# A decoder layer's expert stage: the last down-projection matmul reads 64 rows instead of 128, and the zero padding behind the other 64 goes

## Chip, cores and metric

The kernel runs on one core of a Trainium2 chip. The metric is the device time of one execution in microseconds (us), lower is better. TensorE (PE) is shown in the profile as two rows, its matmuls (PE) and its weight loads (PEld); DVE is VectorE, ACT is ScalarE, POOL is GpSimd, SP is SyncE.

## What is computed

One pre-norm decoder layer on x of shape (4, 512, 512), in fp32: self-attention in a window, cross-attention over a context, and a mixture of experts. The change touches the experts alone. Cut down, the reference does there, with E = 64 experts, capacity CAP = 256 tokens, hidden size I = 192, width d = 512:

```python
xe = jnp.zeros((E, CAP, d), x.dtype).at[se, pos].set(xf[tok], mode='drop')
h = jax.nn.silu(jnp.einsum('ecd,edi->eci', xe, gate_proj)) * jnp.einsum('ecd,edi->eci', xe, up_proj)
ye = jnp.einsum('eci,eid->ecd', h, down_proj)
contrib = jnp.where(valid[:, None], ye[se, posc], 0.0) * flat_w[order][:, None]
out = jnp.zeros((m, d), x.dtype).at[tok].add(contrib)
```

## The kernel before

The stages follow one another: self-attention (`sa_` tiles), cross-attention (`xa_`), routing (`ro_`), and the experts (`ex_` tiles, `ew_` for the weights as loaded). Each engine runs a program of its own, and semaphores tie them.

**Split precision.** A product of fp32 matrices is made of matmuls in a reduced format (F32R). Each operand is split into a high part (a copy, rounded) and a low part (the operand less its high part); `product` issues high x high, high x low and low x high into one PSUM bank. In the experts `wh`/`wl` are the parts of the gate and up weights, `xh`/`xl` of the tokens, `dh`/`dl` of the down weights and `hh`/`hl` of the hidden activations.

**The experts, one step of `loop` for each of the 64.** POOL gathers the tokens of the expert two ahead by indirect DMA (`gather`) and adds results of the expert two behind to DRAM (`add`). ACT and DVE split the next expert's weights. PE does `up(e)` (36 matmuls of 256 columns into `ba` and `bb`), then `turn(e + 1)` (8 transposes of the next tokens into `bx`), then `down(e - 1)`. The order on PE is fixed by the program; SP loads weights four experts ahead (`RING`).

**The down-projection.** I = 192 is 128 + R, with R = 64. The token slots of an expert are two halves, j = 0 and 1, each with a PSUM bank `by[j]`. For each half PE issues five matmuls, each with 128 columns of weights (the tokens of the half) and 512 moving columns: three for the first 128 rows of the hidden size, through `product` (L72 to L74), and two for the last R rows:

```python
pe.matmul(by[j][:], hh[:, i, 1, at], dh[:, i, 1], start=False, stop=False)
pe.matmul(by[j][:], hl[:, i, 1, at], dh[:, i, 1], start=False, stop=True).then_inc(s_dn, 1)
```

The layout packs the last R rows twice: in `dh[:, i, 1]` rows 0 to 63 hold the high part of the down weights and rows 64 to 127 their low part; in `hh[:, i, 1]` both halves hold the same high part of the activations. So the first of the two (L1699) gives high x high and high x low at once, over 128 rows. In `hl[:, i, 1]` rows 0 to 63 hold the low part of the activations and rows 64 to 127 hold zeros, written once by POOL before its first gather. So L1700 gives low x high over rows 0 to 63 and adds nothing over rows 64 to 127. PE waits for that fill (`s_zero`) before its first transpose.

**Where else PE uses part of its array.** Cross-attention's `scores` (L1115) issues matmuls over 64 rows in pairs, one on rows 0 to 63 and one on rows 64 to 127; `values` (L1127) uses 17 columns of the array, four matmuls side by side; `turn_out` (L1135) transposes on the whole array. Self-attention's scores (L568) use 96 rows.

Of the kernel before, what the change touches and what calls it, by code (L numbers as in the profile page):

```python
# [5 lines left out]
F32 = mybir.dt.float32  # L6
# [62 lines left out]
def product(pe, out, hi_l, lo_l, hi_r, lo_r, chunks, part=None, stop=True):  # L69

    for c in part or range(chunks):
        pe.matmul(out, hi_l(c), hi_r(c), start=(c == 0), stop=False)  # L72
        pe.matmul(out, hi_l(c), lo_r(c), start=False, stop=False)  # L73
        last = pe.matmul(out, lo_l(c), hi_r(c), start=False, stop=(stop and c == chunks - 1))  # L74
    return last
# [1336 lines left out]
def experts(nc, ident, token, target, xn3, weights_of, odd_sum, out):  # L1412

    R = I - P
# [3 lines left out]
    with ExitStack() as ctx:  # L1418
        m = Phase(nc, ctx, "ex")
# [3 lines left out]
        dh = m.sb("dh", [P, 2, 2, D], F32R)  # L1423
# [7 lines left out]
        hl = m.sb("hl", [P, 2, 2, CAP], F32R)  # L1431
# [8 lines left out]
        by = [m.ps(f"by{i}", [P, D]) for i in range(2)]  # L1440
# [2 lines left out]
        st_y = [m.sem(f"st_y{k}") for k in range(RING)]  # L1443
        ld_sum = [m.sem(f"ld_sum{i}") for i in range(PIECES)]
        s_sum = [m.sem(f"sum{i}") for i in range(PIECES)]
        st_out, s_zero = m.sem("st_out"), m.sem("zero")
        counters = []

        def counter(name):
            counters.append(m.sem(name))  # L1450
            return counters[-1]

        s_wh, s_wl, s_dh, s_dl, s_xT, s_xh, s_xl, s_gu = [counter(n) for n in "wh wl dh dl xT xh xl gu".split()]
        s_sg, s_h, s_hh, s_hl, s_dn, s_yA, s_yD = [counter(n) for n in "sg h hh hl dn yA yD".split()]

        with nc.Block() as block:  # L1456
            @block.sync
            def _(sp):
                for c in counters:
                    sp.sem_inc(c, START)  # L1460

        def wait(eng, sem, count):

            if not isinstance(count, int) or count > 0:
                eng.wait_ge(sem, START + count)
# [3 lines left out]
        def loop(eng, first, step, last):  # L1469

            first()
            for e in range(RING + 1):
                step(e, e % RING, e // RING)
            with eng.Fori(1, ROUNDS) as r:
                for k in range(1, RING + 1):
                    step(RING * r + k, k % RING, r + k // RING)
            for e in range(RING * ROUNDS + 1, E):
                step(e, e % RING, e // RING)
            last()
# [28 lines left out]
        @block.gpsimd  # L1508
        def _(pool):
            def gather(e):  # L1510
                if e >= RING:
                    pool.wait_ge(s_yA, START + e - RING + 1)
                    pool.wait_ge(s_yD, START + e - RING + 1)
                for j in range(CT):
                    at = CT * e + j
                    pool.indirect_dma_start(out=xg[:, e % RING, j, :], out_offset=None, in_=xn3,  # L1516
                                            in_offset=bass.IndirectOffsetOnAxis(token[:, at:at + 1], 0))\
                        .then_inc(ld_g[e % RING], 16)

            def add(e):  # L1520
                pool.wait_ge(s_yA, START + e + 1)
                pool.wait_ge(s_yD, START + e + 1)
                if e > 1:
                    pool.wait_ge(st_y[(e - 2) % RING], 16 * CT * ((e - 2) // RING + 1))
                for j in range(CT):
                    at = CT * e + j
                    pool.indirect_dma_start(out=odd_sum if e % 2 else out, out_offset=bass.IndirectOffsetOnAxis(target[:, at:at + 1], 0),  # L1527
                                            in_=y[:, e % RING, j, :], in_offset=None, bounds_check=NT * P - 1,
                                            oob_is_err=False, compute_op=ALU.add)\
                        .then_inc(st_y[e % RING], 16)  # L1530

            pool.memset(hl[R:2 * R, :, 1].bitcast(F32), 0.0).then_inc(s_zero, 1)
            gather(0)
            gather(1)
            for e in range(E):
                if e + 2 < E:
                    gather(e + 2)
                if e >= 2:
                    add(e - 2)
            add(E - 2)  # L1540
            add(E - 1)
# [128 lines left out]
        @block.tensor  # L1670
        def _(pe):
            def turn(e, k, r):
                pe.wait_ge(ld_g[k], 16 * CT * (r + 1))
                for j in range(CT):
                    wait(pe, s_xl, CT * e + j - 1)
                    for c in range(C):
                        last = pe.transpose(bx[j][:, c, :], xg[:, k, j, c * P:(c + 1) * P], ident[:])  # L1677
                    last.then_inc(s_xT, 1)

            def up(e, i):  # L1680
                pe.wait_ge(s_wl, START + 2 * e + 2)
                pe.wait_ge(s_xl, START + CT * e + CT)
                wait(pe, s_h, 2 * e - 2)
                for n, out in enumerate((ba[i][:, 0], ba[i][:, 1], bb[i][:])):
                    last = product(pe, out, lambda c: wh[:, i, c, n], lambda c: wl[:, i, c, n], lambda c: xh[:, i, c],
                                   lambda c: xl[:, i, c], C)
                last.then_inc(s_gu, 1)

            def down(e, i):
                pe.wait_ge(s_dl, START + 2 * e + 2)  # L1690
                pe.wait_ge(s_hh, START + 3 * e + 3)
                pe.wait_ge(s_hl, START + 2 * e + 2)
                for j in range(CT):
                    wait(pe, (s_yA, s_yD)[j], e)
                    at = slice(j * P, (j + 1) * P)
                    product(pe, by[j][:], lambda c: hh[:, i, 0, at], lambda c: hl[:, i, 0, at], lambda c: dh[:, i, 0],
                            lambda c: dl[:, i], 1, stop=False)

                    pe.matmul(by[j][:], hh[:, i, 1, at], dh[:, i, 1], start=False, stop=False)  # L1699
                    pe.matmul(by[j][:], hl[:, i, 1, at], dh[:, i, 1], start=False, stop=True).then_inc(s_dn, 1)  # L1700

            def first():
                pe.wait_ge(s_zero, 1)
                turn(0, 0, 0)

            def step(e, k, r):
                i = k % 2
                up(e, i)
                if not isinstance(e, int) or e < E - 1:
                    turn(e + 1, (k + 1) % RING, r + (k + 1) // RING)  # L1710
                if not isinstance(e, int) or e > 0:
                    down(e - 1, 1 - i)

            loop(pe, first, step, lambda: down(E - 1, 1))


def decoder_layer(nc, consts, x, context, w_qkv, w_out, b_out, wq, wk, wv, w_router, w_gate, w_up, w_down, out):
# [7 lines left out]
    with ExitStack() as ctx:  # L1725
        ident, logits = [ctx.enter_context(nc.sbuf_tensor(*a)) for a in (("ident", [P, P], F32), ("logits", [P, NT, E], F32))]
        with nc.sbuf_tensor("stage", [P, 3 * C * D], F32) as stage, nc.semaphore("ld_wq") as ld_q, \
                nc.semaphore("ld_wk") as ld_k, nc.semaphore("ld_wv") as ld_v:
            w_w = (ld_q, ld_k, ld_v)

            def prefetch(sp):
                for i, w in enumerate((wq, wk, wv)):
                    sp.dma_start(stage[:, i * C * D:(i + 1) * C * D].rearrange("p (c d) -> p c d", c=C),
                                 w.rearrange("(c p) d -> p c d", p=P)).then_inc(w_w[i], 16)

            self_attention(nc, consts, ident, prefetch, tiles(x), w_qkv, w_out, b_out, x1)
            cross_attention(nc, ident, stage, w_w, tiles(context), w_router, x1, x2, xn3, logits)
            with nc.Block() as block:
                @block.sync
                def _(sp):  # L1740
                    for s in w_w:
                        sp.sem_clear(s)
        token, target = [ctx.enter_context(nc.sbuf_tensor(*a)) for a in (
            ("token", [P, E * CT], I32), ("target", [P, E * CT], I32))]
        weights_of = ExpertWeights(nc, ctx, w_gate, w_up, w_down)
        odd_sum = nc.dram_tensor("odd_sum", (NT * P, D), F32).ap()
        route(nc, consts, logits, token, target, xn3, weights_of, odd_sum)
        experts(nc, ident, token, target, xn3.rearrange("n p d -> (n p) d"), weights_of, odd_sum, rows)
# [49 lines left out]
```

## Time and profile before

| | |
|---|---|
| median of 3 runs | 1790.92 us (1788.41 to 1794.43) |
| profiled execution | 1788.41 us, of which the span of the trace is 1786.3 us |
| PE busy (matmuls) | 1482.8 us, 83% of the span |
| PE busy (weight loads) | 1126.6 us, 63% |
| DVE, ACT, POOL busy | 63%, 59%, 34% |
| mean granted TensorE clock | 0.916 of full |

The span is the time from the first to the last instruction; 2.1 us of the execution lie around it. An engine's busy time is summed over its instructions' records, overlaps counted once. The start of a matmul is recorded and its end is modelled, so matmuls that follow each other closely overlap in the records; the pitch from start to start, or from end to end, is what a matmul costs in a dense stream.

### The profile page before, as it was taken

Reading aid. Unit: us, or ns where it says so; the run is one execution under the profiler, and the core shown is the slowest. Engines: PE = TensorE matmul, PEld = TensorE weight load, DVE = VectorE, ACT = ScalarE, POOL = GpSimd, SP = SyncE. Lnnn points to the kernel's source line nnn. Section 1 sums busy time; section 2 is a strip of 40 time slices with the busy share of each in tenths; the row PEclk is TensorE's granted clock in tenths of the full one; section 3 lists DMA queues with packets and bytes.
Section 4 is the critical chain, followed back from the end, with each engine's and each line's share of the span. In section 5 each row is a group of like instructions: output and inputs, shape, how many; then the busy total and the mean of one; then the engine's idle time right before and its main releaser. Section 6 shows DMA issues by size and latency. Waiting matters only on the chain. (4 is left out here: it accounts for less than half of the span.)

```text
span 1786.3 us, 30313 instructions
## 1 busy us (share of the span) xinstructions
PE 1482.8 (83%) x10066; PEld 1126.6 (63%) x10066; DVE 1117.9 (63%) x2039; ACT 1049.8 (59%) x2046; POOL 606.5 (34%) x432
## 2 busy tenths in 40 slices
PE   3989888988858888798897988435999999999990
PEld 2777677777747327425633832325899999999980
DVE  4667676667637326524813642677788888888872
ACT  3555554555525783694585578013677777777760
POOL 2444343444410000000000000021477777777760
PEclk9999999999989999898989989555999999999995
DMA  5000000000010002002002000522799999999978
GB/s 210 1 19 19 19 19 25 12 25 13 13 62 1 1 22 74 1 1 95 1 1 93 2 1 1 177 90 67 214 300 292 300 299 298 295 299 287 301 158 304
DMA packets 84771, 197.03 MB, mean 110 GB/s; under 512 B 13689, under 2 KB 13945, under 8 KB 83136
## 3 DMA queue, kind: packets, MB, share of 16 engines
q1 hardware_dynamic: 55424, 126.32, 20.0%
q0 software_dynamic: 28672, 68.33, 17.1%
q8 instruction: 71, 1.16, 0.3%
q10 hardware_dynamic: 576, 0.98, 0.2%
q14 instruction: 28, 0.23, 0.0%
HBM read 143.53 MB, written 55.05 MB: 111 GB/s over the span
## 5 line engine op out<-in xcount | busy, mean ns | idle before, releaser
L893 ACT ACTIVATE stage<-xa_ring 128x1024 f32<-128x1024 f32 x256 | 239.0, 1041 | 23.5 <-PE xa_ring L1115 23.5
L273 POOL TENSOR_TENSOR sa_prob<-sa_prob,sa_rinv 128x1024 f32<-128x1024 f32 x64 | 121.2, 1894 | 243.3 <-DVE sa_rinv L436 243.3
L1516 POOL DMA_INDIRECT ex_xg<-xn,token x128 | 172.1, 1344 | 82.8 <-issue 63.3
L793 POOL TENSOR_TENSOR xa_ve<-xa_mv,xa_eps 128x4 f32<-128x4 f32 x8 | 1.6, 199 | 583.5 <-DVE xa_mv L915 583.5
L331 ACT ACTIVATE sa_prob<-sa_sc_ps,sa_nmax 128x256 f32<-128x256 f32 x256 | 117.8, 472 | 110.3 <-DVE sa_nmax L423 110.3
L1127 PE MATMUL xa_out<-stage,xa_v 128*17 128x512 f32 x1024 | 140.2, 620 | 21.5 <-ACT stage L893 13.1
L72 PE MATMUL ex_ba<-ex_xh,ex_wh 128*128 128x256 f32 x512 | 150.7, 294 | 3.7 <-DVE ex_xl L1625 3.7
L74 PE MATMUL ex_ba<-ex_xh,ex_wl 128*128 128x256 f32 x512 | 145.8, 285 | 0.0
L73 PE MATMUL ex_ba<-ex_xl,ex_wh 128*128 128x256 f32 x512 | 145.7, 285 | 0.0
L1612 DVE TENSOR_TENSOR ex_wl<-ew_raw,ex_wh 128x1024 fp32r<-128x1024 f32 (+1 forms) x128 | 116.9, 955 | 35.9 <-ACT ex_wh L1555 35.9
L1031 DVE COPY xa_oT<-xa_out 128x512 f32<-128x512 f32 x32 | 22.1, 692 | 165.4 <-PE xa_out L1127 165.4
L423 DVE TENSOR_REDUCE sa_nmax<-sa_sc_ps 128x2 f32<-128x512 f32 x128 | 83.1, 687 | 65.2 <-PE sa_sc_ps L568 65.0
L1527 POOL DMA_INDIRECT out_dram<-ex_y,target x64 | 103.0, 1610 | 23.1 <-issue 23.1
L72 PEld LDWEIGHTS ex_ba<-ex_xh,ex_wh 128*128 128x128 f32 x512 | 98.6, 193 | 19.4 <-issue 19.4
L1527 POOL DMA_INDIRECT odd_sum<-ex_y,target x64 | 102.7, 1605 | 22.5 <-issue 18.9
L1555 ACT ACTIVATE ex_wh<-ew_raw 128x1024 fp32r<-128x1024 f32 (+1 forms) x128 | 100.2, 831 | 7.8 <-PEq L1456 7.8
L1115 PE MATMUL xa_ring<-xa_qT,xa_kT 64*128 64x512 f32 x512 | 99.0, 465 | 5.2 <-DVE xa_qT L974 2.9
L1115 PEld LDWEIGHTS xa_ring<-xa_qT,xa_kT 64*128 64x128 f32 x512 | 40.8, 195 | 97.7 <-issue 93.4
L1104 PE MATMUL xa_ring<-ident,xa_stack 128*128 128x128 f32 x512 | 75.0, 288 | 33.0 <-DVE xa_stack L966 11.8
L73 PEld LDWEIGHTS ex_ba<-ex_xl,ex_wh 128*128 128x128 f32 x512 | 99.0, 193 | 0.0
L74 PEld LDWEIGHTS ex_ba<-ex_xh,ex_wl 128*128 128x128 f32 x512 | 98.9, 193 | 0.0
L1104 PEld LDWEIGHTS xa_ring<-ident,xa_stack 128*128 128x128 f32 x512 | 60.9, 148 | 51.4 <-issue 24.5
(223 smaller groups left out, 4308.5 us busy)
## 6 DMA issues: line engine op xcount, KB each, us to landing
ew_raw<-in_L_ffn_gate_proj_dram SPq DMA_DIRECT2D x64, 384.0 KB, 5.7
ew_raw<-in_L_ffn_up_proj_dram SPq DMA_DIRECT2D x64, 384.0 KB, 7.6
ew_rawd<-in_L_ffn_down_proj_dram SPq DMA_DIRECT2D x64, 256.0 KB, 5.0
ew_rawd<-in_L_ffn_down_proj_dram SPq DMA_DIRECT2D x64, 128.0 KB, 6.6
sa_x<-in_x_dram SPq DMA_DIRECT2D x16, 256.0 KB, 2.6
x<-sa_x SPq DMA_DIRECT2D x16, 256.0 KB, 2.0
stage<-in_ctx_dram SPq DMA_DIRECT2D x16, 256.0 KB, 3.4
stage<-x SPq DMA_DIRECT2D x16, 256.0 KB, 4.3
```

The costliest lines, as they stand in the source:

```text
L72: pe.matmul(out, hi_l(c), hi_r(c), start=(c == 0), stop=False)
L73: pe.matmul(out, hi_l(c), lo_r(c), start=False, stop=False)
L74: last = pe.matmul(out, lo_l(c), hi_r(c), start=False, stop=(stop and c == chunks - 1))
L273: pool.tensor_tensor(prob[:, 4 * g:4 * g + 4, :], prob[:, 4 * g:4 * g + 4, :], rinv[:, 4 * g:4 * g + 4].unsqueeze(2).to_broadcast([P, 4, 2 ...
L331: act.activation(prob[:, h, :], sc_ps[p][:, i, :], ACT.Exp, bias=nmax[:, h:h + 1], accum_out=rsum[:, h:h + 1]).then_inc(s_ex[p], 1)
L893: act.activation(prob[:, u // 2 % 2, 2 * (u % 2):2 * (u % 2) + 2, :], ring[u % 3][:], ACT.Exp, scale=D2 ** -0.5).then_inc(s_ex[u % 3], 1)
L1104: last = pe.transpose(turn_banks[q % 2][:, a, :], stack[:, 2 * (4 * q + a):2 * (4 * q + a) + 2, :].bitcast(F32) .rearrange("p h w -> p (h ...
L1115: last = pe.matmul(ring[u % 3][:, i, :], kT[half, pair, kt * P:(kt + 1) * P], qT[half, pair, :], start=True, stop=True)
L1127: last = pe.matmul(out_ps[32 * i:32 * i + D2 + 1, :], v[:, kt, 4 * g + i, :], prob[:, w % 2, i, :], start=(kt == 0), stop=(kt == T - 1))
L1516: pool.indirect_dma_start(out=xg[:, e % RING, j, :], out_offset=None, in_=xn3, in_offset=bass.IndirectOffsetOnAxis(token[:, at:at + 1], 0))\
L1527: pool.indirect_dma_start(out=odd_sum if e % 2 else out, out_offset=bass.IndirectOffsetOnAxis(target[:, at:at + 1], 0), in_=y[:, e % RING, ...
L1612: dve.tensor_tensor(lo, src, hi.bitcast(F32), ALU.subtract).then_inc(s_wl, 1)
```

## The change

The last matmul of each half reads only rows 0 to 63 of both operands. The zero fill of the other rows, its semaphore and the wait for it go.

```diff
-        st_out, s_zero = m.sem("st_out"), m.sem("zero")
+        st_out = m.sem("st_out")
...
-            pool.memset(hl[R:2 * R, :, 1].bitcast(F32), 0.0).then_inc(s_zero, 1)
             gather(0)
             gather(1)
...
                     pe.matmul(by[j][:], hh[:, i, 1, at], dh[:, i, 1], start=False, stop=False)
-                    pe.matmul(by[j][:], hl[:, i, 1, at], dh[:, i, 1], start=False, stop=True).then_inc(s_dn, 1)
+                    pe.matmul(by[j][:], hl[0:R, i, 1, at], dh[0:R, i, 1], start=False, stop=True).then_inc(s_dn, 1)
...
             def first():
-                pe.wait_ge(s_zero, 1)
                 turn(0, 0, 0)
```

## Rows read from the trace of the kernel before

**Rows 1.** By stage: PE, PEld, DVE, ACT, POOL busy us; PEclk, DMA share, GB/s.

```profile
0.00:594.00 594.00, 488.68 (x3600) 390.21 (x3600) 378.83 (x660) 298.17 (x798) 208.16 (x158) 0.95 0.10 33
...
1282.00:1740.00 458.00, 456.64 (x3248) 420.93 (x3247) 394.13 (x661) 355.60 (x722) 354.81 (x239) 1.00 1.03 284
```

**Rows 2.** Who waited for whom, 1282 us to the end: total us, times, longest.

```profile
PE ex_by L72 <- ACT ex_y L1583: 1.4, 1, 1.4
```

**Rows 3.** Chain that ended last, one step of the experts: start, us, what.

```profile
1401.44 0.87 PE ex_bx L1677 x8
...
1403.24 0.23 PE ex_by L1700
...
1409.01 0.22 PE ex_bx L1677 x2
```

**Rows 4.** Timeline of PE's matmuls, a down-projection: start, us.

```profile
1403.31 0.40 PE L72 MATMUL ex_by<-ex_dh,ex_hh 128*128 128x512 f32 x1
...
1404.22 0.39 PE L1700 MATMUL ex_by<-ex_dh,ex_hl 128*128 128x512 f32 x1
1404.46 0.36 PE L72 MATMUL ex_ba<-ex_xh,ex_wh 128*128 128x256 f32 x1
1404.65 0.28 PE L73 MATMUL ex_ba<-ex_xl,ex_wh 128*128 128x256 f32 x1
```

**Rows 5.** Timeline of the weight loads in that stretch.

```profile
1403.08 0.19 PEld L72 LDWEIGHTS ex_by<-ex_dh,ex_hh 128*128 128x128 f32 x1
...
1404.00 0.19 PEld L1700 LDWEIGHTS ex_by<-ex_dh,ex_hl 128*128 128x128 f32 x1
1404.43 0.19 PEld L72 LDWEIGHTS ex_ba<-ex_xh,ex_wh 128*128 128x128 f32 x1 [0.24 <-issue]
```

**Rows 6.** Timeline of matmuls, cross-attention: whole array, then 64 rows.

```profile
1061.18 0.27 PE L1135 MATMUL xa_b<-ident,xa_oT 128*128 128x128 f32 x1
1061.38 0.50 PE L1115 MATMUL xa_ring<-xa_qT,xa_kT 64*128 64x512 f32 x2
```

**Rows 7.** The weight loads at that place.

```profile
1061.38 0.30 PEld L1115 LDWEIGHTS xa_ring<-xa_qT,xa_kT 64*128 64x128 f32 x4 [0.17 <-issue]
```

**Rows 8.** Timeline of matmuls, experts: the same widths, whole array throughout.

```profile
1401.93 0.38 PE L1677 MATMUL ex_bx<-ident,ex_xg 128*128 128x128 f32 x2
1402.07 0.47 PE L72 MATMUL ex_by<-ex_dh,ex_hh 128*128 128x512 f32 x1
```

**Rows 9.** Timeline, cross-attention: 64 rows, then 128 rows.

```profile
1061.72 0.40 PE L1115 MATMUL xa_ring<-xa_qT,xa_kT 64*128 64x512 f32 x2
...
1062.04 0.13 PEld L1127 LDWEIGHTS xa_out<-stage,xa_v 128*17 128x17 f32 x8 [0.36 <-issue]
1062.05 0.62 PE L1127 MATMUL xa_out<-stage,xa_v 128*17 128x512 f32 x4
```

**Rows 10.** Timeline of matmuls, self-attention: 96 rows, then 128 rows.

```profile
51.01 0.59 PE L568 MATMUL sa_sc_ps<-sa_kT,sa_qT 96*128 96x256 f32 x2
51.44 0.27 PE L538 MATMUL sa_tn_ps<-ident,sa_prob 128*128 128x128 f32 x1
```

**Rows 11.** Chain that ended last, where the experts begin.

```profile
1239.59 0.52 POOL ex_hl L1532
1240.11 0.35 issue
1240.46 1.20 POOL ex_xg L1516
...
1241.96 5.01 DMA ex_xg<-xn,token
...
1247.11 1.95 PE ex_bx L1677 x8
```

**Rows 12.** Timeline of PE's matmuls, between the last two down-projections.

```profile
1736.28 0.39 PE L1700 MATMUL ex_by<-ex_dh,ex_hl 128*128 128x512 f32 x1
1738.03 0.47 PE L72 MATMUL ex_by<-ex_dh,ex_hh 128*128 128x512 f32 x1 [1.36 <-ACT ex_y L1583]
```

## Prediction

> **What bounds the kernel now.** I read the busy time by stage first. In the experts' steady stretch PE is busy 456.6 of 458 us and the granted clock is 1.00, the upper of its two levels (2.4 GHz); DVE is busy 394 us, ACT 356, POOL 355 [rows 1]. Then the list of waits: PE's matmuls wait there for another engine once, 1.4 us in all, although the DMA share is as full as PE [rows 2, 1]. Then the chain that ended last, because a busy PE is not yet a dense one: from one group of transposes to the next lie 1409.01 - 1401.44 = 7.57 us, the chain is PE piece upon piece, and L1700 holds 0.23 us of it [rows 3]. So an expert costs what its matmuls cost on PE, and what the change does to the pitch of PE's stream is paid 64 times, with nothing to hide it. The profile's 1788.41 us are 2.5 us below the median of 1790.92; I sum against 1788.4 and put the 2.5 back at the end.
>
> **The memset and its wait.** The fill takes 0.52 us on POOL, and the first gather starts 0.87 us after it began (1240.46 - 1239.59); the first gather's DMA releases PE's first transpose, and all of it is on the chain [rows 11]. PE's wait for the semaphore is satisfied long before the gathered tokens land at 1247, so its removal gives nothing. Removing the fill: at most -0.87 us if the gather moves up by all of it, 0 if the landing is set by something else. I take -0.9.
>
> **The 64-row matmul by itself.** It appears 128 times, two per expert. It streams the same 512 columns. Cross-attention has this form, 64 rows by 128 columns with 512 moving: its record is 0.40 us for a pair once the weights are there, against 0.39 us for L1700 now [rows 9, 4]. The pair overlaps because its members sit on different halves of the array; here there is one matmul alone, and the next one needs all rows. So halving the rows saves 0.
>
> **The change of form ahead of it.** L1700 now follows L1699 at the dense pitch because its weights are loaded while L1699 streams: the load of the second L1700 starts at 1404.00, 0.22 us before its matmul [rows 4, 5]. What happens when the row form changes is to be seen where cross-attention goes from whole-array transposes to 64-row matmuls. The last transpose starts at 1061.18 and ends at 1061.45; the load of the 64-row weights starts only at 1061.38, and the matmuls at the same 1061.38, with 0.50 us instead of 0.40 [rows 6, 7, 9]. Their end is 1061.88, so end to end 0.43 us. The same widths with no change of form, 128 columns and then 512, are in the experts: 1401.93 + 0.38 = 1402.31, then 1402.07 + 0.47 = 1402.54, that is 0.23 us [rows 8]. The difference is 0.20 us: about 0.10 in which the array runs empty before the load may start, and about 0.10 of load that no matmul covers. The other way is there too: after 64-row matmuls that start at 1061.72, the load for 128 rows starts at 1062.04, 0.32 us later, against a pitch of 0.23 [rows 9, 3]: 0.09 us of empty array again (that load is 17 columns wide, so its uncovered part is small).
>
> The Trainium skill says the same of the first part (TensorEngine Tiling (Array Packing), Key Properties): changing the tiling mode, not merely the tile, drains TensorE. By that rule this change pays at each switch, by the trace it does so too, and the trace has the price.
>
> **The sum.** Per expert PE's order is: half 0 (four whole-array, one 64-row), half 1 (the same), then the next `up`. That makes four switches where there were none:
> - into L1700, twice: 2 x 0.20 = 0.40 us.
> - out of half 0's L1700 into half 1's L72, whose load is now done ahead, 0.23 us before its matmul [rows 4, 5]: 0.20 us.
> - out of half 1's L1700 into `up`. Here part is paid already: the load of L72 starts at 1404.43, only 0.03 us before its matmul, whose record is 0.36 against 0.28 us [rows 4, 5]. The start goes from 1404.46 - 1404.22 = 0.24 us after L1700's to 0.32, +0.08, and the uncovered load from 0.08 to 0.10, +0.02: 0.10 us.
>
> Together 0.70 us, a step of 8.27 us instead of 7.57. Experts 0 to 61 are followed by an `up` on the path: 62 x 0.70 = 43.4 us. Expert 62's down-projection is followed by 1738.03 - 1736.28 = 1.75 us in which PE waits for ACT and the last activations, which its 0.6 us more do not reach [rows 12]: 0. Expert 63's has three switches on the path to the end: 0.6. With the fill: 43.4 + 0.6 - 0.9 = +43.1 us, 1831.5 us in the profiled execution's terms, 1834 beside the median.
>
> Bounds of a switch: below, 0.09 us, the empty array alone, if the load can be done ahead after all; above, 0.20 at all four. That is 62 x 0.36 + 0.27 - 0.9 = +21.7 us and 62 x 0.80 + 0.6 - 0.9 = +49.3 us. I take the 0.20, since rows 6 and 7 are this very switch in this very form. The other engines cover nothing and get more slack: DVE is busy 394 of 458 us and its work per expert does not grow. Nor does a longer step start a collision: SP's weight loads and POOL's gathers are released once per expert, and less often now.
>
> **Rivals.**
> - *The load hides, only the drain is paid.* In the trace every load after a change of form is the first of a group that waits on a semaphore, while L1700's load waits on none, so it might be taken ahead. Against it: half 1's L72 waits on a semaphore too, and where the form stays its load is taken ahead all the same, at 1403.08 for a matmul at 1403.31 [rows 4, 5]; the load at 1061.38 is not [rows 7]. Cost +21.7 us: 1812 to 1813. The Trainium skill (TensorE: Matmul & The Clock Gate, step 1 of Part 2) says that loads are pulled ahead of running matmuls when they go to the background weight buffer; taken alone that rule would make this case the true one, and rows 6 and 7 speak against it.
> - *No switch at all.* Self-attention's 96-row matmuls are followed by 128-row ones with no gap: 51.01 + 0.59 = 51.60, then 51.44 + 0.27 = 51.71, that is 0.11 us for 128 columns [rows 10]. If a lone 64-row matmul were put on the array like those, only the fill is left: 1790. Against it: the members of L1115's pair run within one record of 0.40 us, which needs both to hold a half of the array each, also the one on rows 0 to 63, the form used here [rows 9].
> - *Faster.* If a lone 64-row matmul streamed in the time that each of a pair has for itself, half of 0.23 us, and nothing was paid for the switch, 128 x 0.115 = 14.7 us would go, with the fill 15.6: 1775. Against it: the record is 0.40 us, not half. It decides from a pitch under 0.19 us after L1700 (5.4 us over 128).
> - *The clock falls as well.* The experts run at 1.00, self-attention with its gaps at 0.95 on average [rows 1]. If the new gaps brought the experts to 0.95, 5% of some 485 us is another 24 us: 1858. Against it: PE would still be in its stream over nine tenths of each step, 7.57 of 8.27 us.
>
> **How the numbers follow.** This measurement can tell about 0.3% (5.4 us) from no change. The forecast, both parts of the switch paid, 0.72, for about 1834 us. Load hidden, 0.12. No switch, 0.08, which is within 0.3%. Faster, 0.03. Clock as well, 0.05. Slower: 0.72 + 0.12 + 0.05 = 0.89; same 0.08; faster 0.03. The range 1810 to 1842 holds the first two cases with their bounds (1812 and 1840) and leaves out the rest, 0.16.
>
> **What would show it.** In the changed profile: L1700 as 64*128, its load starting no earlier than some 0.07 us before L1699's record ends and its matmul at the same moment with about 0.49 us; half 1's L72 at about 0.49 instead of 0.40; 0.6 us of weight-load idle per expert where there was 0.24; a period of 8.27 us from one group of transposes to the next; the clock still 1.00. The first gather 0.87 us earlier against the stage's begin. Wrong I am if the load of L1700 still starts 0.22 us before its matmul (load hidden), or the chain still has 0.23 us for it and 7.57 for the step (no switch).

## The result, and the profile after

The changed kernel takes 1835.59 us (median of 4 runs, 1833.61 to 1843.49), the kernel before 1789.66 us (4 runs, 1786.74 to 1794.43). The ratio of the runs is 1.0265, with a 95% interval of 1.0232 to 1.0299 (the two medians alone give 1.0257): slower, and inside the predicted range of 1810 to 1842 with 1834 as its value. The profiled executions are 1788.41 and 1835.34 us, with spans of 1786.3 and 1833.4 us: 47.1 us to explain.

One step of the experts, in the chain that ended last of the changed kernel (start, us, what). Code lines are one less than before from the memset on, so L1699 is now the 64-row matmul and L1698 the whole-array one ahead of it.

```profile
1408.20 0.87 PE ex_bx L1676 x8
...
1411.55 0.43 PE ex_by L1699
1411.98 0.32 PE ex_ba L72
...
1416.49 0.33 PE ex_bx L1676 x3
```

The step is 1416.49 - 1408.20 = 8.29 us, against 7.57 in [rows 3]. L1699 now takes 0.43 us of the chain where the same place took 0.23 [rows 3].

The timeline of the matmuls at that place (start, us), beside [rows 4], and then the weight loads, beside [rows 5]:

```profile
1410.35 0.50 PE L72 MATMUL ex_by<-ex_dh,ex_hh 128*128 128x512 f32 x1
...
1411.15 0.40 PE L1698 MATMUL ex_by<-ex_dh,ex_hh 128*128 128x512 f32 x1
1411.48 0.50 PE L1699 MATMUL ex_by<-ex_dh,ex_hl 64*128 64x512 f32 x1
1411.91 0.39 PE L72 MATMUL ex_ba<-ex_xh,ex_wh 128*128 128x256 f32 x1
```

```profile
1411.48 0.18 PEld L1699 LDWEIGHTS ex_by<-ex_dh,ex_hl 64*128 64x128 f32 x1 [0.36 <-issue]
1411.91 0.19 PEld L72 LDWEIGHTS ex_ba<-ex_xh,ex_wh 128*128 128x128 f32 x1 [0.25 <-issue]
```

Two things are to be seen. L1699's load starts at 1411.48, 0.33 us after L1698's start instead of with it, and L1698's record ends at 1411.55: the load waits until the matmul ahead of it is all but through. And the matmul starts with its load and lasts 0.50 us, 0.10 more than with the weights in place. The same happens at half 1's L72, 0.50 us. L1699's load waits for nothing on a semaphore and is held back all the same. The list of waits has this for all L1699s together, in the stretch from 1282 us on (`<- issue` says that the profile names nothing that it waited for):

```profile
PEld ex_by L1699 <- issue: 45.1, 124, 0.4
```

That is 0.36 us of load idle at each of 124. The loads of L72 behind an L1699 stand idle for 0.25 us, so an expert has about 1.22 us of it (twice 0.36, twice 0.25). The clock did not take part (PE, PEld, DVE, ACT, POOL busy; PEclk, DMA share, GB/s), 1.00 as in [rows 1]:

```profile
1282.00:1740.00 458.00, 458.00 (x2988) 381.33 (x2988) 368.34 (x607) 332.67 (x662) 329.79 (x222) 1.00 1.02 270
```

PE's records cover all 458 us of this stretch although it now does 2988 matmuls in it instead of 3248 [rows 1]: a matmul's record takes in the wait for its own load (0.50 us for 0.40). The busy share hides this cost completely; the pitch shows it.

**Where the 47.1 us lie.** The transposes, first and last start of all 512, before and then after:

```profile
L1677 PE MATMUL ex_bx<-ident,ex_xg x512: 272/273/447, 1247.1 to 1727.4; 128*128 128x128 f32 x171
```

```profile
L1676 PE MATMUL ex_bx<-ident,ex_xg x512: 270/273/474, 1249.1 to 1773.7; 128*128 128x128 f32 x171
```

Between them lie 480.3 and 524.6 us: +44.3, which is 0.726 us for each of the 61 down-projections between them. It is the same at each: wherever a down-projection lies between two groups of transposes, they start 7.56 to 7.57 us apart before and 8.27 to 8.30 after. The first transpose is 2.0 us later, most of it in stages that the change does not touch (ACT's first work in the experts starts 1.8 us later, below). The last 64-row matmul starts at 1787.70 against 1740.15 for the last L1700, of which 1.3 us come after the last transposes, and the final sum is 0.5 us shorter. 2.0 + 44.3 + 1.3 - 0.5 = 47.1.

### The profile page after: what moved, and what is told of

Its sections match the earlier page's. It is cut to its first block and busy times, and to the rows that moved or that the text cites. A ratio compares the mean times of both kernels' runs of the same rounds, so it can differ in the third digit from the quotient of the medians.

```text
span 1833.4 us, 30310 instructions
## 1 busy us (share of the span) xinstructions
PE 1529.5 (83%) x10066; PEld 1120.1 (61%) x10066; DVE 1123.8 (61%) x2039; ACT 1057.9 (58%) x2046; POOL 608.8 (33%) x431
## 5 line engine op out<-in xcount | busy, mean ns | idle before, releaser
L72 PE MATMUL ex_ba<-ex_xh,ex_wh 128*128 128x256 f32 x512 | 152.9, 299 | 3.7 <-DVE ex_xl L1624 3.7
L72 PEld LDWEIGHTS ex_ba<-ex_xh,ex_wh 128*128 128x128 f32 x512 | 98.5, 192 | 19.7 <-issue 19.7
L1569 ACT ACTIVATE ex_sg<-ex_ba 128x256 f32<-128x256 f32 x64 | 24.6, 385 | 122.2 <-PE ex_bb L74 122.2
```

## The experiments

Ten kernels, run in three groups beside the kernel before on the same chip. The steps are read from the chain of each, from the start of one group of transposes to the next.

| kernel | changes of form per expert | step, us | time, us | ratio (95% interval) |
|---|---|---|---|---|
| wait_split | 0 | 7.48 | 1784.70 | 0.9966 (0.9943 to 0.9989) |
| before, rows96 | 0 | 7.57 | rows96: 1791.42 | 0.9998 (0.9981 to 1.0015) |
| two_switches | 2 | 7.87 | 1810.83 | 1.0125 (1.0097 to 1.0154) |
| adjacent | 2 | 7.89 | 1814.74 | 1.0150 (1.0122 to 1.0177) |
| narrow | 4, two with a short load | 8.13 | 1823.07 | 1.0162 (1.0133 to 1.0192) |
| changed, keep_fill | 4 | 8.29 | keep_fill: 1839.30 | 1.0268 (1.0237 to 1.0299) |
| wait_split_64 | 4 | 8.29 | 1836.60 | 1.0252 (1.0220 to 1.0283) |
| eight_switches | 8 | 9.08 | 1886.24 | 1.0526 (1.0497 to 1.0554) |

fill_late (one run, 1788.55 us) and tokens_first (1841.88 us, ratio 1.0274, 1.0245 to 1.0304) are told below.

### Fewer rows, or another form of the array?

**rows96.** From the kernel before, fill kept:

```diff
-pe.matmul(by[j][:], hl[:, i, 1, at], dh[:, i, 1], start=False, stop=True).then_inc(s_dn, 1)
+pe.matmul(by[j][:], hl[0:96, i, 1, at], dh[0:96, i, 1], start=False, stop=True).then_inc(s_dn, 1)
```

> The kernel before with the last matmul of each half over rows 0 to 95 (64 to 95 hold zeros, the fill is kept). Theory (the cost is that of a change between two forms of the array, and 96 rows count as the whole array): no switch, the loads stay 0.22 us ahead, step 7.57 us, time 1790 us as before. Rival (any matmul over fewer than 128 rows is paid for): step 8.29 us, 1835 us. A time between would mean a price that grows with the rows left out.

Its chain:

```profile
1405.68 0.87 PE ex_bx L1677 x8
...
1407.47 0.23 PE ex_by L1700
1407.71 0.23 PE ex_by L72
...
1413.25 0.87 PE ex_bx L1677 x8
```

The dense pitch of 0.23 us, a step of 7.57, ratio 0.9998. So it is not the smaller number of rows as such that is paid for. 96 rows behave like the whole array, 64 do not; no run here has a number between them.

### How many changes of form, and where

**two_switches.** From the changed kernel: both 64-row matmuls behind the rest of the down-projection.

```diff
                     pe.matmul(by[j][:], hh[:, i, 1, at], dh[:, i, 1], start=False, stop=False)
-                    pe.matmul(by[j][:], hl[0:R, i, 1, at], dh[0:R, i, 1], start=False, stop=True).then_inc(s_dn, 1)
+                for j in range(CT):
+                    at = slice(j * P, (j + 1) * P)
+                    pe.matmul(by[j][:], hl[0:R, i, 1, at], dh[0:R, i, 1], start=False, stop=True).then_inc(s_dn, 1)
```

> The changed kernel with both halves' 64-row matmuls put last, one behind the other: two changes of form per expert instead of four, the same number of 64-row matmuls. Theory: into the first 0.20 us, the second at the dense pitch of 0.23 with its load done ahead, out into the next up 0.11: 0.31 us per expert, step 7.88 us, 1790 + 62 x 0.31 + 0.20 = 1809 us. Rival (each 64-row matmul is slow by itself, 0.43 us wherever it stands): 0.40 us for the two and what follows them, step 7.97 or more; if the whole 0.72 us belongs to the two matmuls, 8.29 us and 1835 us.

```profile
1402.69 0.87 PE ex_bx L1676 x8
...
1405.40 0.66 PE ex_by L1701 x2
1406.06 0.32 PE ex_ba L72
...
1410.57 0.87 PE ex_bx L1676 x8
```

The two 64-row matmuls take 0.66 = 0.43 + 0.23 us: only the first, the one behind a whole-array matmul, pays. With the 0.32 of `up`'s first, where the kernel before has 0.21, that is the 0.31 us expected, 1811 us for 1809 expected. The 64-row matmul is not slow by itself.

**adjacent.** From the changed kernel: half 0 ends with its 64-row matmul and half 1 begins with its own, the rest of half 1 after it.

```diff
...
+                low(0, start=False, stop=True).then_inc(s_dn, 1)
+                wait(pe, s_yD, e)
+                low(1, start=True, stop=False)
+                to = slice(P, 2 * P)
+                pe.matmul(by[1][:], hh[:, i, 1, to], dh[:, i, 1], start=False, stop=False)
...
```

> The changed kernel with half 0 ending and half 1 beginning with its 64-row matmul: two changes of form per expert, both inside the down-projection, none before the next up. Theory: into 0.20 us, out 0.20 us, the change into up gone: step 7.97 us, 1790 + 63 x 0.40 = 1815 us, and up's first record back at 0.36 us. Rival (a change of form costs the same 0.18 us wherever it is, 0.72 / 4): step 7.93 us, the same as for the variant with both at the end.

```profile
1402.53 0.87 PE ex_bx L1676 x8
...
1404.33 0.66 PE ex_by L1693 x2
1404.98 0.43 PE ex_by L1704
...
1406.12 0.11 PE ex_ba L72
...
1410.42 0.87 PE ex_bx L1676 x8
```

Into and out of the 64 rows cost 0.20 us each, as expected. The step missed: 7.89 us, not 7.97. `up`'s first matmul has 0.11 us from end to end, where in [rows 4] it has 0.21 (1404.22 + 0.39 = 1404.61 to 1404.46 + 0.36 = 1404.82), as if its load had never been late. The time, 1815 us, was as expected; the step is the sharper measure, and by it the count was off by 0.08. The rival's 7.93, by which the place of a change makes no difference, is nearer, though not for its reason: each change costs 0.20 and not 0.18, and something else of the kernel before has gone.

**eight_switches.** From the changed kernel: each half's 64-row matmul in two of 256 columns, each between whole-array matmuls (the lines that these replace are left out here).

```diff
...
+                    pe.matmul(by[j][:, 0:D // 2], hl[0:R, i, 1, at], dh[0:R, i, 1, 0:D // 2], start=False, stop=False)
+                    pe.matmul(by[j][:], hl[:, i, 0, at], dh[:, i, 0], start=False, stop=False)
+                    pe.matmul(by[j][:, D // 2:D], hl[0:R, i, 1, at], dh[0:R, i, 1, D // 2:D], start=False, stop=False)
+                    pe.matmul(by[j][:], hh[:, i, 1, at], dh[:, i, 1], start=False, stop=True).then_inc(s_dn, 1)
```

> The changed kernel with each half's 64-row matmul cut into two of 256 columns, each between two whole-array matmuls: eight changes of form per expert, none of them before up. Theory: 8 x 0.20 us and 2 x 0.01 for the cut: 1.62 us per expert, step 9.19 us, 1790 + 63 x 1.62 = 1892 us. Rival (the price goes by the columns streamed over 64 rows, which are as many as in the changed kernel): step 8.3 us, 1835 us.

```profile
1404.99 0.87 PE ex_bx L1676 x8
...
1406.32 0.31 PE ex_by L1697
1406.63 0.43 PE ex_by L1698
...
1414.07 0.33 PE ex_bx L1676 x3
```

The 64-row matmuls of 256 columns take 0.31 = 0.11 + 0.20 us, the whole-array ones behind them 0.43 = 0.23 + 0.20: the price does not go with the columns streamed. The step is 9.08 us, again 0.1 below the 9.19 expected, and the time 1886 us for 1892.

**narrow.** From the changed kernel; it leaves out 96 of the 128 tokens' low part in the last rows, and so doesn't compute the whole result. The two matmuls of the last rows also change places.

```diff
+                    pe.matmul(by[j][0:32], hl[0:R, i, 1, j * P:j * P + 32], dh[0:R, i, 1], start=False, stop=False)
+                    pe.matmul(by[j][:], hh[:, i, 1, at], dh[:, i, 1], start=False, stop=True).then_inc(s_dn, 1)
```

> Leaves out 96 of the 128 tokens' low part in the last rows: the 64-row matmul loads 32 columns of weights instead of 128, and stands between L74 and the whole-array matmul of the last rows in each half, four changes of form per expert, none before up. Theory (a change is 0.10 us of empty array and then the load, uncovered, at its own length): into 0.10 + 0.03, out 0.10 + 0.10: 0.66 us per expert, step 8.23 us, 1790 + 63 x 0.66 = 1832 us. Rival (0.20 us per change whatever the load is): step 8.37 us, 1840 us. The pitch from the 64-row matmul's neighbour before it to its own end tells them apart more sharply than the time.

```profile
1405.73 0.87 PE ex_bx L1676 x8
...
1407.29 0.35 PE ex_by L1698
1407.64 0.43 PE ex_by L1699
...
1413.86 0.87 PE ex_bx L1676 x8
```

With 32 columns to load, the matmul takes 0.35 us, 0.12 over the pitch, where 128 columns cost 0.20. So a change of form is about 0.10 us until the next load may start, plus the load in full: 0.02 for 32 columns, 0.10 for 128. The expectation of 0.13 and 0.20 holds; the step, 8.13 us, missed the 8.23 by 0.10, much as the two before it had missed theirs. The time is 1823 us for 1832, a little less than the step accounts for (the profiled execution took 1826). (The form 64*32 also changes the columns in use, which this kernel doesn't tell apart from the rows.)

### What was 0.09 us too much

In the kernel before, VectorE makes the last low part of the tokens just before `up`'s first load. VectorE's timeline, the last matmul ahead of `up` and `up`'s first load, before, and then VectorE and the same load in the changed kernel:

```profile
1418.20 1.29 DVE L1625 TENSOR_TENSOR ex_xl<-ex_bx,ex_xh 128x512 fp32r<-128x512 f32 x2
...
1419.36 0.39 PE L1700 MATMUL ex_by<-ex_dh,ex_hl 128*128 128x512 f32 x1
...
1419.56 0.19 PEld L72 LDWEIGHTS ex_ba<-ex_xh,ex_wh 128*128 128x128 f32 x1 [0.24 <-issue]
```

```profile
1410.44 0.68 DVE L1624 TENSOR_TENSOR ex_xl<-ex_bx,ex_xh 128x512 fp32r<-128x512 f32 x1
...
1411.91 0.19 PEld L72 LDWEIGHTS ex_ba<-ex_xh,ex_wh 128*128 128x128 f32 x1 [0.25 <-issue]
```

Before, the low parts end at 1419.49 and the load starts at 1419.56, whereas L1700 had started at 1419.36 and the load could have started with it. So the late load of [rows 5] looks like a wait for VectorE. In the changed kernel the low parts end at 1411.12, 0.79 us before the load: where changes of form lengthen PE's step, VectorE is in time, and that wait is gone. Two kernels tested it.

**tokens_first.** From the kernel before: VectorE makes the next tokens' low parts between the two products of `inner`.

```diff
+            def inner_rest(e, i):
                 dve.tensor_tensor(h[0:R, i, 1], bb[i][R:2 * R], sg[0:R, i, 1], ALU.mult).then_inc(s_h, 1)
...
                 if ahead:
                     tokens(e + 1, 1 - i)
+                inner_rest(e, i)
                 inner_low(e, i)
```

> The kernel before, whole array throughout, with one change of order on VectorE: the next tokens' low parts are made ahead of the second product of the hidden activations. Idea: up's first load starts only when VectorE has made the last low part (1404.36 us against a load at 1404.43), so 0.09 us of each step is a wait and not a drain. Theory: that load is then taken ahead, step 7.48 us, 1790 - 62 x 0.09 = 1784 us. Rival (the load is late for another reason, or ScalarE, which then gets the hidden activations 1.2 us later, becomes the bound): step 7.57 us or longer, 1790 us or more.

1842 us, a clear miss. The list of waits, 1282 to 1740 us, and one step in the chain that ended last:

```profile
ACT ex_hh L1575 <- DVE ex_h L1632: 133.7, 55, 2.5
...
PEld ex_ba L72 <- issue: 54.5, 55, 1.0
```

```profile
1418.41 0.44 DVE ex_h L1632
...
1421.79 1.48 ACT ex_wh L1555 x2
...
1426.74 0.44 DVE ex_h L1632
```

The rival came in: ScalarE stands 2.4 us per step in its fixed order, waiting for the second product, so its weight split for the next expert comes late, VectorE with it, and `up`'s load is late by 1.0 us instead of 0.24. The chain runs through VectorE and ScalarE and no longer through PE, and its step is 1426.74 - 1418.41 = 8.33 us. So this kernel doesn't test the idea about `up`'s load; the next one does.

**wait_split.** From the kernel before: the first product waits for the SiLU that it reads, not for both.

```diff
-                dve.wait_ge(s_sg, START + 2 * e + 2)
+                dve.wait_ge(s_sg, START + 2 * e + 1)
                 dve.tensor_tensor(h[:, i, 0], ba[i][:, 1], sg[:, i, 0], ALU.mult).then_inc(s_h, 1)
+                dve.wait_ge(s_sg, START + 2 * e + 2)
```

> The kernel before, with VectorE's first product of the hidden activations waiting for the first SiLU alone instead of for both. Theory (the dense step is 7.48 us, and the kernel before stands at 7.57 because up's first load waits for VectorE's last low part of the tokens): VectorE's chain comes 0.28 us earlier, the load is taken ahead, step 7.48 us, 62 x 0.087 = 5.4 us less, 0.997 of the kernel before, 1785 us. Rival (the 0.09 us belong to the load itself and not to VectorE): step 7.57 us, no change.

```profile
1409.30 0.87 PE ex_bx L1678 x8
...
1412.46 0.12 PE ex_ba L72
...
1416.78 0.76 PE ex_bx L1678 x7
```

The step is 7.48 us and `up`'s first matmul has the dense 0.12. The list of waits from 1282 to 1740 us has no wait of `up`'s load any more, where the kernel before has 60. Ratio 0.9966 (0.9943 to 0.9989), 1784.7 us for 1785 expected: the fastest kernel of this study, faster than the kernel before and the changed one.

**wait_split_64.** The same edit on the changed kernel.

> The changed kernel with the same earlier wait on VectorE. Theory (the step is 7.48 us and 0.20 for each change of form, whether or not the tokens are early): with four changes of form the tokens are in time already, so the step stays 8.29 us and the time that of the changed kernel, 1.0265 of the kernel before. Rival (the wait for VectorE is still part of the changed step): step 8.20 us, 5 us less than the changed kernel.

```profile
1410.17 0.87 PE ex_bx L1677 x8
...
1413.52 0.43 PE ex_by L1700
1413.95 0.32 PE ex_ba L72
...
1418.46 0.87 PE ex_bx L1677 x8
```

8.29 us, unchanged. With this the steps of all kernels in which PE sets the pace, but for the kernel before and rows96, follow one line, 7.48 us and 0.20 for each change of form with a full load: 7.88 for two (7.87 and 7.89 measured), 8.28 for four (8.29), 9.08 for eight (9.08), and for narrow 7.48 + 2 x 0.12 + 2 x 0.20 = 8.12 (8.13). The kernel before lies 0.09 above its own floor, so the change cost 0.80 of which 0.09 had been paid as a wait.

### The fill

**keep_fill.** The changed matmul alone; memset, semaphore and wait as before.

> The changed matmul alone: the zero fill on POOL and PE's wait for it stay as in the kernel before. Theory now (the fill was hidden, since the first gather starts about 0.85 us after the stage begins with it or without it): the first gather 0.84 us after ACT's first weight split, the same as the changed kernel, 1835 us. Rival (the prediction's term): 0.9 us more than the changed kernel, the first gather 0.87 us after the fill begins and the fill on the chain.

**fill_late.** From the kernel before:

```diff
-            pool.memset(hl[R:2 * R, :, 1].bitcast(F32), 0.0).then_inc(s_zero, 1)
             gather(0)
             gather(1)
+            pool.memset(hl[R:2 * R, :, 1].bitcast(F32), 0.0).then_inc(s_zero, 1)
```

> The kernel before with the fill behind the first two gathers on POOL. Theory (the fill is hidden): the first gather starts 0.84 us behind ACT's first weight split as before, time within noise of 1790 us. Rival (the fill delays the gather): the gather starts some 0.3 us behind ACT's first split, and PE's first transpose 0.5 to 0.9 us earlier.

The timeline where the experts begin, in the kernel before (its fill and first gather, at 1239.59 and 1240.46, are in [rows 11]), in keep_fill, in fill_late and in the changed kernel:

```profile
1239.62 1.57 ACT L1555 ACTIVATE ex_wh<-ew_raw 128x1024 fp32r<-128x1024 f32 x2 [7.85 <-PEq L1456]
```

```profile
1243.29 0.52 POOL L1532 MEMSET ex_hl<- 64x512 f32 x1 [56.99 <-POOLq L1456]
1243.31 1.57 ACT L1555 ACTIVATE ex_wh<-ew_raw 128x1024 fp32r<-128x1024 f32 x2 [7.84 <-PEq L1456]
1244.15 1.20 POOL L1516 DMA_INDIRECT ex_xg<-xn,token  x1 [0.35 <-issue]
```

```profile
1239.50 1.57 ACT L1555 ACTIVATE ex_wh<-ew_raw 128x1024 fp32r<-128x1024 f32 x2 [7.84 <-PEq L1456]
1240.31 1.20 POOL L1516 DMA_INDIRECT ex_xg<-xn,token  x1 [57.83 <-issue]
```

```profile
1241.42 1.57 ACT L1554 ACTIVATE ex_wh<-ew_raw 128x1024 fp32r<-128x1024 f32 x2 [7.85 <-PEq L1456]
1242.23 1.20 POOL L1516 DMA_INDIRECT ex_xg<-xn,token  x1 [57.84 <-issue]
```

The first gather is 0.84 us behind ACT's first split with the fill ahead of it, and 0.81 without: the fill was worth 0.03 us. The fill lies within some 0.8 us that pass on POOL before its first gather in any case; what they are the traces don't show. PE's first transpose doesn't come earlier without the fill either: it is 7.5 us behind ACT's first split in the kernel before, in keep_fill and in fill_late, and 7.7 in the changed kernel. The times alone couldn't tell 0.9 us: keep_fill against the kernel before, 1.0268, cannot be told from the changed kernel's 1.0265, and fill_late has one run. By the traces all of the change's cost is in the matmul.

## Why the prediction was right, and where it was not

- **PE is the bound and a longer pitch is paid in full.** Right for all but a ninth: +44.3 us between first and last transposes, 61 times 0.726. But "the other engines cover nothing" didn't hold: the four changes of form cost 0.80 us per expert, and 0.09 of it went into a wait for VectorE that the kernel before had already (7.57 against wait_split's 7.48 us).
- **The 64-row matmul saves nothing by itself.** Right: two in a row have the pitch of 0.23 us (two_switches). The rival "faster" falls.
- **Into the 64 rows 0.20 us, out 0.20 us.** Right, and both parts of it: 0.33 us from L1698's start to the load, 0.50 us of record. The price was read from another stage, from a transpose and a 64-row pair [rows 6], and held for 512-column neighbours, for 256-column ones and for loads without a semaphore. The rival "the load hides" falls by L1699's load at 1411.48. The Trainium skill (TensorEngine Tiling (Array Packing), Key Properties) has changing the tiling mode drain the engine: the traces agree, about 0.10 us each time; the other 0.10 is the load behind it. One sign was put too low: the prediction named 0.6 us of weight-load idle per expert, and 1.22 came.
- **Out into `up` 0.10 us.** Measured 0.32 - 0.21 = 0.11 us, but the reason given was wrong, and that the number came out is luck. The 0.08 of load already uncovered was taken as a property of that place; it was a wait for VectorE, which this change made disappear, and which three of the later expectations (adjacent, eight_switches, narrow) carried along as a miss of 0.08 to 0.11 us per step.
- **The fill, -0.9 us.** Wrong. The step said that the first gather started 0.87 us after the fill began and would move up; it named 0 as the other bound and chose the wrong one. The chain showed the memset ahead of the gather [rows 11] because it was the instruction before it on POOL, not because it held it back. Measured: 0.03 us.
- **No switch.** The rival from the 96-row matmuls [rows 10] was right about 96 rows (rows96) and wrong about 64.
- **The clock.** 1.00 in the stage, as forecast.
- **The sum.** +43.1 us forecast, +47.1 between the profiled executions: 45.6 on the experts' steps and their end (44.0 forecast: the step is 0.726 us longer, not 0.70), 0.9 for the fill that did not come back, and 1.5 outside of both: 2.0 us ahead of the first transpose, less 0.5 in the final sum. 1.6 + 0.9 + 1.5 = 4.0. The medians lie 45.9 us apart, and that 1834 us stand so close to 1835.59 is in part luck, as runs of one kernel lie some 8 to 10 us apart.

## What to carry to other kernels

Zero rows in a matmul of 512 columns cost nothing here: with 96 rows and with 128 its pitch is 0.23 us. Trimming them to 64 rows, another form of the array, cost 0.20 us into it and 0.20 us out (granted clock 1.00, 128 columns of weights), so matmuls of another form belong together, or should be padded up to their neighbours' form. Count changes of form per step, and judge by the pitch of the stream, since the busy share of PE did not show the loss. And an instruction that stands ahead of another in the chain is no proof that its removal moves it.

## What was not expected

- The kernel before stood 0.09 us per step above its own floor, so that adjacent, eight_switches and narrow came out 0.08 to 0.11 us per step below what was expected of them.
- The first gather of a stage on POOL starts about 0.81 us behind ACT's first work, with nothing ahead of it in the trace.
- One semaphore wait on VectorE, one SiLU too strict, was worth 0.09 us per step and 0.34% of the whole time; the change of order on the same engine that was meant to win the same 0.09 us lost 2.7%.
